# The first feed-forward matrix loaded by quarters, from the last attention iteration on

## What was changed

`W1` becomes four tensors of their own, `W1q[0]` to `W1q[3]`, one for each quarter of its columns, which live through both blocks. Attention buffers that used to have places of their own (`WA`, `lnT`, `q`, `k`, `v`, `xs`, `Kt`, `ksq`, `Bt[0]`, `qd[0]`) become views into them. SyncE loads each quarter with one 2 MB DMA in attention's last iteration (`sp_w1`, ahead of that iteration's stores to `x2scratch`), after waits for the last use of what lies there. The 32 pieces of `W1` go out of block b's list of loads, those of `W2` stay, again with at most 8 under way. TensorE waits for a quarter (`e_w1`) ahead of `hs` = 0, 8, 16 and 24 of block 0.

```diff
@@ -81,6 +81,9 @@
 
         PS = [ctx.enter_context(nc.psum_tensor(f"PB{i}", [128, 512], F32)) for i in range(8)]
         ident = sb(ctx, "ident", [128, 128], BF16)
+
+        W1q = [sb(ctx, f"W1_bf{i}", [128, 8 * D], BF16) for i in range(4)]
+        e_w1 = [sem(f"e_w1_{i}") for i in range(4)]
         IDB = ident[:]
 
         def psb(i):
@@ -134,7 +137,7 @@
             "g_set", "g_dec", "g_s0b", "g_v", "g_t", "g_mul"))
 
         with ExitStack() as ca:
-            WA = sb(ca, "WA", [128, 8 * D], BF16)
+            WA = W1q[0]
             WB = sb(ca, "WB", [128, 8 * D], BF16)
             Wf1 = sb(ca, "Wf1_bf", [128, 8 * HD], BF16)
             Wf2 = sb(ca, "Wf2_bf", [128, D], BF16)
@@ -149,22 +152,22 @@
             nw = sb(ca, "nw", [128, 8])
             epsc = sb(ca, "epsc", [128, 4])
             zcol = sb(ca, "zcol", [128, 1])
-            xs = sb(ca, "xs", [128, 2 * D])
+            xs = W1q[2][:, 0:4096].bitcast(F32)
             cNf = sb(ca, "cNf", [128, 1024])
-            lnT = sb(ca, "lnT", [128, 8 * MACRO], BF16)
+            lnT = W1q[1][:, 0:2048]
             lncol = sb(ca, "lncol", [128, 32])
-            q = sb(ca, "q", [128, 2048], BF16)
-            k = sb(ca, "k", [128, 2048], BF16)
-            v = sb(ca, "v", [128, 2048], BF16)
+            q = W1q[1][:, 2048:4096]
+            k = W1q[1][:, 4096:6144]
+            v = W1q[1][:, 6144:8192]
             y = sb(ca, "y", [128, 2048], BF16)
-            ksq = sb(ca, "ksq", [128, 2048], BF16)
+            ksq = W1q[3][:, 6144:8192]
             foh = [sb(ca, f"foh{i}", [128, 512], BF16) for i in range(2)]
             lam = sb(ca, "lam", [128, U * (C + 1)])
             NE = 2
             E = [sb(ca, f"E{i}", [128, 8 * (C + 1)]) for i in range(NE)]
-            Bt = [sb(ca, f"Bt{i}", [128, U * 128], BF16) for i in range(2)]
-            Kt = sb(ca, "Kt", [128, U * 128], BF16)
-            qd = [sb(ca, f"qd{i}", [128, U * C], BF16) for i in range(2)]
+            Bt = [W1q[3][:, 0:4096], sb(ca, "Bt1", [128, U * 128], BF16)]
+            Kt = W1q[2][:, 4096:8192]
+            qd = [W1q[3][:, 4096:6144], sb(ca, "qd1", [128, U * C], BF16)]
             Mx = sb(ca, "Mx", [128, 2048])
             Aq = sb(ca, "Aq", [128, U * C], BF16)
             Ktm = sb(ca, "Ktm", [128, U * 128], BF16)
@@ -1314,6 +1317,31 @@
                             wh["Wo"].ap()[kp * 256:(kp + 1) * 256, :].rearrange("(k p) j -> p k j", p=128)
                             ).then_inc(d_stage[kp % 2], 16)
 
+            def sp_w1(e):
+
+
+                l = NMA - 1
+                e.wait_ge(d_ffn, 32)
+                for p in range(4):
+                    if p == 0:
+                        keys = (("be", l),)
+                    elif p == 1:
+                        keys = (("f2", l, 3),)
+                        e.wait_ge(d_vh, 64 * NMA)
+                        e.wait_ge(v_mul, 8 * NMA)
+                        e.wait_ge(g_mul, 4 * NMA)
+                    elif p == 2:
+                        keys = tuple((nm, l, hp) for nm in ("Kt", "Aq") for hp in range(4))
+                        e.wait_ge(v_xn, 2 * NMA)
+                    else:
+                        keys = (("ss", l), ("R", l - 1, 1, 3), ("O", l - 1, 1, 1))
+                    for key in keys:
+                        b, n = USE[key]
+                        e.wait_ge(bank_full[b], n)
+                    e.dma_start(W1q[p][:].rearrange("p (k j) -> p k j", k=8),
+                                wbf["w1"].ap()[:, p * 1024:(p + 1) * 1024].rearrange("(k p) j -> p k j", p=128)
+                                ).then_inc(e_w1[p], 16)
+
             def sync_a(e):
                 sp_x(e, 0)
                 for dst, src in ((ident, c_ident), (mask, c_mask), (rowsum, c_rowsum),
@@ -1338,6 +1366,8 @@
                 for it in range(-1, NMA):
                     m, n, d = it, it + 1, it + 2
                     vm, vn, vd = valid(m), valid(n), valid(d)
+                    if m == NMA - 1:
+                        sp_w1(e)
                     if vd:
                         b, f = USE["q", d, 3]
                         e.wait_ge(bank_full[b], f)
@@ -1384,7 +1414,6 @@
                 blk.sync(sync_a)
 
         with ExitStack() as cb:
-            W1 = sb(cb, "W1_bf", [128, 8 * FFN], BF16)
             W2 = sb(cb, "W2_bf", [128, 32 * D], BF16)
             b1s = sb(cb, "b1s", [32, 128])
             b2s = sb(cb, "b2s", [1, 1024])
@@ -1431,20 +1460,12 @@
                 e.dma_start(ident32[:], c_ident32.ap()).then_inc(e_c, 16)
                 e.dma_start(b1s[:], wh["b1"].ap().rearrange("(a b) -> a b", a=32)).then_inc(e_b, 16)
                 e.dma_start(b2s[:], wh["b2"].ap()[None, :]).then_inc(e_b, 16)
-                e.wait_ge(d_ffn, 32)
-
-                for i in range(64):
-                    if i >= 8:
-                        e.wait_ge(e_w[i % 8], 16 * (i // 8))
-                    if i < 32:
-                        p, kk = i // 8, i % 8
-                        e.dma_start(W1[:, kk * FFN + p * 1024:kk * FFN + (p + 1) * 1024],
-                                    wbf["w1"].ap()[kk * 128:(kk + 1) * 128,
-                                                   p * 1024:(p + 1) * 1024]).then_inc(e_w[i % 8], 16)
-                    else:
-                        kk = i - 32
-                        e.dma_start(W2[:, kk * D:(kk + 1) * D],
-                                    wbf["w2"].ap()[kk * 128:(kk + 1) * 128, :]).then_inc(e_w[i % 8], 16)
+
+                for kk in range(32):
+                    if kk >= 8:
+                        e.wait_ge(e_w[kk % 8], 16 * (kk // 8))
+                    e.dma_start(W2[:, kk * D:(kk + 1) * D],
+                                wbf["w2"].ap()[kk * 128:(kk + 1) * 128, :]).then_inc(e_w[kk % 8], 16)
                 sp_xb(e, 1)
                 for m in range(NM):
                     if m + 2 < NM:
@@ -1575,11 +1596,11 @@
                             pe_ltb(e, m + 1, 0 if hs == 20 else 1)
                         if i >= 3:
                             e.wait_ge(s_h, i - 2)
+                        if m == 0 and hs % 8 == 0:
+                            e.wait_ge(e_w1[hs // 8], 16)
                         for kk in range(8):
-                            if m == 0 and hs % 8 == 0:
-                                e.wait_ge(e_w[kk], 16 * (hs // 8 + 1))
                             t = e.matmul(PS[UPB[i % 3]][:, 0:MACRO],
-                                         W1[:, kk * FFN + hs * 128:kk * FFN + (hs + 1) * 128],
+                                         W1q[hs // 8][:, kk * D + hs % 8 * 128:kk * D + (hs % 8 + 1) * 128],
                                          lnTB[m % 2][:, kk * MACRO:(kk + 1) * MACRO],
                                          start=(kk == 0), stop=(kk == 7))
                         t.then_inc(q_h, 1)
@@ -1591,7 +1612,7 @@
                             if i == 0:
                                 e.wait_ge(s_h, 32 * m + hs + 1)
                                 if m == 0:
-                                    e.wait_ge(e_w[hs % 8], 16 * (4 + hs // 8 + 1))
+                                    e.wait_ge(e_w[hs % 8], 16 * (hs // 8 + 1))
                             t = e.matmul(PS[DNB[i]][:], hfm[:, hs * MACRO + s * 128:hs * MACRO + (s + 1) * 128],
                                          W2[:, hs * D + j * 512:hs * D + (j + 1) * 512],
                                          start=(hs == 0), stop=(hs == 31))
```

## The computation

```python
def attn(x):                                 # (16, 2048, 1024), 8 heads of 128
    q, k, v = silu(x @ Wq), silu(x @ Wk), silu(x @ Wv)
    log_f = log_sigmoid(x @ Wf1 @ Wf2)
    beta  = sigmoid(x @ Wbeta) * 2.0
    ...                                      # k normalised; recurrence along tokens -> o
    y = o * sigmoid(x @ Wog1 @ Wog2)
    return (rms_norm_per_head(y) * norm_w) @ Wo

def ffn(x):                                  # w1: (1024, 4096), w2: (4096, 1024)
    return relu(x @ w1 + b1) @ w2 + b2

x = x + attn(layernorm(x))
x = x + ffn(layernorm(x))
```

## Where the time went without the edit

| | |
|---|---|
| time, median of 3 runs | 2723.61 us (2716.11 to 2738.41) |
| profiled execution | 2722.42 us, span of its slowest core 2720.9 us |
| spans of the 8 cores | 2701.1 to 2720.9 us |
| mean granted TensorE clock of the 8 cores | 0.854 to 0.858 of full speed |
| TensorE busy in the span | 2028.4 us (75%) |
| VectorE busy | 1434.8 us (53%) |
| ScalarE busy | 1153.6 us (42%) |
| GpSimd busy | 574.6 us (21%) |

### One profiled run, no edit

The page is one execution under the profiler, slowest core; times in us unless marked ns, Lnnn a source line. Parts: engine busy times, 40 slices in busy tenths (PEclk is TensorE's granted clock), DMA queues, the critical chain, the costliest instruction groups (busy, mean ns, idle before and its releaser), DMA issues.

```text
span 2720.9 us, 53082 instructions; the slowest of 8 cores (2701.1 to 2720.9 us)
## 1 busy us (share of the span) xinstructions
PE 2028.4 (75%) x17733; PEld 1405.5 (52%) x17733; DVE 1434.8 (53%) x2645; ACT 1153.6 (42%) x2179; POOL 574.6 (21%) x403
## 2 busy tenths in 40 slices
PE   3537735677266787677667755539999999999999
PEld 2325514456154465455445534336667766677665
DVE  1577856878478888888888887301111111111110
ACT  1336624556165565566556555312223322233222
POOL 2203303223031232123123321221111211112100
PEclk8768867788687888788788867669999999999999
DMA  9533394334942432332332300461112111121100
GB/s 193 160 109 117 117 133 132 116 129 121 135 137 101 156 112 98 119 132 102 125 133 102 117 16 24 133 224 47 47 47 93 48 47 47 55 86 47 48 16 32
DMA packets 60452, 269.13 MB, mean 99 GB/s; under 512 B 10113, under 2 KB 10401, under 8 KB 51874
## 3 DMA queue, kind: packets, MB, share of 16 engines
q1 hardware_dynamic: 53122, 241.60, 25.9%
q0 software_dynamic: 7072, 24.13, 7.1%
HBM read 239.52 MB, written 58.72 MB: 110 GB/s over the span
## 4 chain that ended last, share of the span: by engine, by line
PE 54%; DVE 20%; issue 10%; DMA 5%; ACT 4%; another core or an unknown queue 4%; DVEq 1%; SPq 0%; ACTq 0%; POOL 0%; POOLq 0%
PE PB L1595 16%; PE PB L1581 16%; PE PB L276 6%; PE PB L315 4%; DVE tmp L680 3%; DVE Tl L682 3%; DMA W_bf<-wbf_w 2%; DVE lam L714 2%; DVE Bt L639 2%; PE PB L435 1%; PE PB L240 1%; PE PB L419 1%; DVE qd L641 1%; PE PB L401 1%
## 5 line engine op out<-in xcount | busy, mean ns | idle before, releaser
L1479 ACT ACTIVATE hfm<-PB,b1c 128x256 bf16<-128x256 f32 x512 | 242.3, 474 | 635.9 <-PE PB L1581 635.4
L1581 PE MATMUL PB<-lnTB,W_bf 128*128 128x256 bf16 x4096 | 459.1, 274 | 44.4 <-ACT hfm L1479 43.4
L1581 PEld LDWEIGHTS PB<-lnTB,W_bf 128*128 128x128 bf16 x4096 | 401.5, 98 | 95.9 <-issue 44.9
L1595 PE MATMUL PB<-W_bf,hfm 128*128 128x512 bf16 x2048 | 444.6, 379 | 0.0
L1205 POOL TENSOR_TENSOR Kt<-k,E 128x1024 bf16<-128x1024 bf16 x64 | 135.9, 2123 | 997.8 <-ACT E L1004 997.8
L1595 PEld LDWEIGHTS PB<-W_bf,hfm 128*128 128x128 bf16 x2048 | 200.4, 98 | 238.2
L1526 DVE TENSOR_TENSOR xB<-PB,xB 128x512 f32<-128x512 f32 x64 | 44.2, 691 | 504.0 <-PE PB L1595 504.0
L276 PE MATMUL PB<-lnT,WA 128*128 128x256 bf16 x1024 | 164.4, 331 | 94.7 <-ACT W L1121 91.0
L1534 POOL TENSOR_TENSOR xB<-xB,xR 128x1024 f32<-128x1024 f32 x32 | 74.9, 2363 | 700.8 <-DMA xR<-x 700.8
L682 DVE TENSOR_TENSOR Tl<-Tl,tmp 128x31 f32<-128x31 f32 (+15 forms) x496 | 177.9, 359 | 52.7 <-DVE tmp L680 1.4
L680 DVE TENSOR_TENSOR tmp<-Tl,cTf 128x31 f32<-128x31 f32 (+15 forms) x496 | 172.5, 348 | 42.0 <-DVE cTf L666 0.2
(11 more groups left out here) (153 smaller groups left out, 3504.3 us busy)
## 6 DMA issues: line engine op xcount, KB each, us to landing
WA<-wbf_Wq SPq DMA_DIRECT2D x15, 2048.0 KB, 8.8
WA<-wbf_Wv SPq DMA_DIRECT2D x15, 2048.0 KB, 8.9
WB<-wbf_Wo SPq DMA_DIRECT2D x14, 2048.0 KB, 10.6
WB<-wbf_Wk SPq DMA_DIRECT2D x13, 2048.0 KB, 8.8
xs<-x SPq DMA_DIRECT2D x16, 1024.0 KB, 6.4
x2scratch<-W SPq DMA_DIRECT2D x64, 256.0 KB, 2.5
wbf_w<-w POOLq DMA_DIRECT2D x2, 8192.0 KB, 86.2
xB<-x2scratch SPq DMA_DIRECT2D x16, 1024.0 KB, 4.9
```

What stands on the lines that cost most here:

```text
L1479: e.activation(hfm[:, hs * MACRO:(hs + 1) * MACRO], PS[UPB[i % 3]][:, 0:MACRO], AF.Relu, bias=b1c[:, hs:hs + 1]).then_inc(s_h, 1)
L1581: t = e.matmul(PS[UPB[i % 3]][:, 0:MACRO], W1[:, kk * FFN + hs * 128:kk * FFN + (hs + 1) * 128], lnTB[m % 2][:, kk * MACRO:(kk + 1) * MACR ...
L1595: t = e.matmul(PS[DNB[i]][:], hfm[:, hs * MACRO + s * 128:hs * MACRO + (s + 1) * 128], W2[:, hs * D + j * 512:hs * D + (j + 1) * 512], sta ...
```

## Expected

The prediction took the passage from attention to feed-forward to be bound by SyncE's list of loads. Taking W1's pieces out saves 28.05 to 28.6 us of 2723.6, with nothing counted for delays: 2695 us, between 2684 and 2713.

## Timing with the edit

The edit saved 1.1% of the run time.

| | before | after |
|---|---|---|
| median of 6 runs each | 2721.57 us | 2693.93 us |
| ratio of after to before | | 0.9894, 95% interval 0.9873 to 0.9915 |
| profiled execution | 2722.42 us | 2691.72 us |
| span of its slowest core | 2720.9 us | 2689.8 us |
| TensorE busy | 2028.4 us | 2029.8 us |

A forecast was written before the change was run, and what follows sets the result against it.

The forecast's parts named there:

- The end of the stall is set by the weight pieces ahead of block 1's loads, not by W1's arrival.: From attention to feed-forward: TensorE's 43.36 us stall ends by how long SyncE takes to issue the weight pieces.
- 28.05 to 28.6 us off: SyncE's list in block b: W1's 32 pieces leave it, saving 1.03 to 1.05% of 2723.6 us, all on the path.
- The stall shrinks to some 15 us and doesn't vanish: TensorE's up-projection: resume at about 1792 us, stall from 43 to some 15 us, since the same order of loads stays.
- The start of the up-projection hardly moves.: Start of the feed-forward block: the wait for W1 there was only part of 1.05 us.
- W1's 8 MB go mostly into idle DMA time in attention: Last attention iteration: four loads take about 35 us; delay of the last scratch stores by a few us counted as nothing.
- The other side: End of attention: late or slow loads, or the views' places, cost over 28 us, time near 2732 us; chance 0.05.

## Afterwards

### Why the prediction was right

The main cause of the gain: in the feed-forward part (block b), the input and residual of the second 256 tokens (block 1) are issued by SyncE behind the feed-forward weights, and the change takes 32 of the 64 pieces of 256 KB out from in front of them. A relu that TensorE needs for a free PSUM bank sits on ScalarE behind block 1's layernorm step, so these two loads set the end of a stall of TensorE. Means over the 8 cores: the loads were issued 58.6 us after block b's first load and are issued 29.1 us after it now; the stall fell from 43.9 to 14.8 us; the first down-projection matmul came 29.2 us earlier, and from there to the end nothing changed (879 us on every core). The median time fell by 27.6 us (27.1 over the runs that the ratio counts), ratio 0.9894 (0.9873 to 0.9915).

- *The end of the stall is set by the weight pieces ahead of block 1's loads, not by W1's arrival.* Right, and shown both ways. With nothing but the order changed in the old kernel (block 1's loads between W1's pieces and W2's), it took 2693.17 us against 2718.09, ratio 0.9883 (0.9789 to 0.9977), and the stall fell to 17.1 us. With W1 loaded early but the list filled up to 64 pieces again (W2 twice), the ratio was 0.9977 (0.9947 to 1.0006) and the stall 40.4 us.
- *28.05 to 28.6 us off, worked out from how long SyncE took to issue one matrix.* Right in size: 29.5 us at the issue of block 1's input, 29.2 us at the down-projection, 27.6 us in the time. From that issue to TensorE's resume it took 21.6 us before and 22.0 after in the mean of the cores; the prediction had 20.0 from one core. Whether the gain is over 1%, which the prediction left at about even odds, the interval of the ratio doesn't settle.
- *The stall shrinks to some 15 us and doesn't vanish, since the order of loads stays.* Right: 14.8 us. With W1 early and block 1's loads put behind the first 8 pieces of W2 there was no stall, and from block b's first load to the first down-projection matmul it took another 17.9 us less (cores 0 to 3).
- *The start of the up-projection hardly moves.* Right: 24.4 us after the first load before, 24.5 us now. So W1's first quarter was in time before the change too.
- *W1's 8 MB go mostly into idle DMA time in attention; nothing is counted for delays.* Right as far as can be seen. They were issued from 1681.5 us on, the DMA engines moved 261 GB/s in the 20 us from 1680 to 1700, and the loads were done by about 1710, some 28 us where the prediction had an estimate of 35. The row that it went by (1700 to 1720 us, share 0.01) covers only their end; from 1680 to 1700 the share was 0.15 before. Block b's first load came at 1730.2 us in the mean, 1732.2 before, so attention wasn't lengthened by much. A delay of a few us isn't excluded: with the new places but W1 loaded late, the first load came at 1727.8 us, and single cores differ by up to 17 us.
- *The other side: late or slow loads, or slower engines because of the new places, costing over 28 us.* Not seen: the loads were done about 18 us ahead of the last scratch stores, and the new places alone, with W1 loaded as before, gave 0.9990 (0.9959 to 1.0021). The 2732 us that the prediction gave for this case has no working.

The Trainium skill's page "DMA: Bandwidth & Descriptors", in "Queues, rings and completion order", says that each DMA engine takes a ring's descriptors in order. The trace is in line with this: block 1's residual, issued at 1767.57 us behind the last weight pieces, released its reader 12.07 us later, where the page of the profile has 7.3 us as the median landing time of these loads. Issued behind 8 pieces of W2 and ahead of the other 24, it released its reader after 8.8 and 9.1 us (cores 0 and 3). Order and sharing of the engines are not told apart by this. The same page's "Rules for kernel authors" advises to issue a DMA early and to wait for it late. Here that paid only by what it took out of the list: with W1 early and the list as long as before, the ratio was 0.9977.

Left open: whether block 1's loads behind the first 8 pieces of W1, with both matrices still in block b's list, would do as well without any early load. This was not tried. The residual can't go out much earlier than that: it has one buffer, which is free only after GpSimd's add of block 0, and where these loads stood behind 8 pieces of W2 it went out 6.7 us after the input for that reason.

### What to carry to other kernels

When a large transfer is moved away, ask what stands behind it in the issuing engine's list: here the weights themselves were in time for the start (the up-projection began 24.4 us after block b's first load without the early load and 24.5 with it), and the 27.6 us were those of a 1 MB input and its residual queued behind them. Follow the releaser through every in-order engine (TensorE waits for a relu, the relu stands behind a layernorm step, that waits for a load) before you price a transfer; then try the order first, which in this kernel gave nearly the same gain (29.2 us off the time from block b's first load to the first down-projection matmul by the early load, 26.6 by the order) with one call moved and no new buffer layout.

### What the runs showed of the hardware

The list of weight pieces goes at the pace of the DMA engines. While it is issued they are busy throughout, as in this stretch of the kernel before (busy time of TensorE, its weight load, VectorE, ScalarE, GpSimd; then granted clock, DMA share, GB/s):

```profile
1780.00:1800.00 20.00, 0.00 (x0) 0.00 (x0) 0.00 (x0) 0.00 (x0) 0.00 (x0) 0.50 1.01 313
```

After the change a piece landed 6.6 us (median) after its issue; 8 pieces of 256 KB in that time are 318 GB/s, an estimate, close to the 321 GB/s that were moved while the list was issued (1740.0 to 1766.8 us). So the 27 to 29 us that the 32 pieces of one matrix took on the slowest cores are the time that its 8 MB take with all 8 cores loading, and SyncE waits for it, since it issues a piece only when the eighth before it has landed.

A stall costs more than its idle time. In the stretch above TensorE stood idle and its granted clock was 0.50 (1.2 GHz). After the stall that the change leaves, 72 up-projection matmuls took 10.57 us on the slowest core (10.0 in the mean of the 8 cores); later 48 of them took 5.40 us, which is 8.10 us for 72. The difference, about 2.5 us on this core and 1.9 in the mean, goes with the clock. Busy time by stretch of the kernel after, for the stall, the 72 matmuls and the next 48 (columns as above):

```profile
1774.20:1788.70 14.50, 0.00 (x0) 0.00 (x0) 3.28 (x7) 1.01 (x4) 8.93 (x4) 0.60 0.68 252
1788.80:1799.40 10.60, 10.60 (x76) 8.41 (x77) 1.47 (x2) 4.39 (x10) 10.03 (x5) 0.75 0.01 3
1799.60:1805.20 5.60, 5.60 (x58) 5.06 (x56) 0.69 (x1) 2.77 (x7) 0.00 (x0) 1.00 0.01 3
```

The granted clock means 0.60 in the stall, 0.75 in the stretch behind it and 1.00 (2.4 GHz) from there on. Without the stall (block 1's loads issued behind the first 8 pieces of W2), the means over the first 160 up-projection matmuls on core 0 show one climb only:

```profile
1759.60:1769.60 10.00, 9.98 (x70) 7.94 (x71) 2.78 (x6) 3.64 (x8) 7.52 (x4) 0.75 1.02 339
1769.60:1779.70 10.10, 10.10 (x97) 9.06 (x95) 1.54 (x2) 5.74 (x14) 0.00 (x0) 1.00 1.03 375
```

So taking away a stall of 15.5 us shortened the time from block b's first load to the first down-projection matmul by 17.9 us (cores 0 to 3): the 160 matmuls took 19.7 us in one piece, where 88 and 72 of them on either side of the stall had taken 21.6, and the up-projection began 0.4 us earlier. The Trainium skill's page "TensorE: Matmul & The Clock Gate" (Part 1, on the clock gate) names two states, half rate when idle and full rate when busy. The rows above agree with two such levels, 0.50 in the long idle stretch and 1.00 in the last one. The change itself gave nothing back of this cost, since it shortens a stall and doesn't remove it: the 72 matmuls behind it took 10.0 us in the mean of the cores both before and after.
